# Gates turned by VectorE instead of TensorE, two banks emptied unweighed, and a GpSimd split held back

## The edit

- `combine_transpose` on TensorE and `combine_columns` on ScalarE go. `turn_combine` on VectorE transposes the gates in blocks of 32 by 32 after `combine_weights`; `combine_t` becomes 128 x 64, and four transfers of 32 partitions each store it. The loads wait for all four.
- The second group's bank is also emptied unweighed (at unit 15) and weighed from the copy; the first five groups are weighed at units 20, 21, 23, 24, 25 instead of 19, 20, 21, 23, 24. The second product of group 5 waits for that emptying and not for the weighing.
- GpSimd's `split_low(1, 0)` waits for seven of the eight normalised token tiles; the wait for all eight behind it goes. On TensorE the fifth unit's pass with low weights moves behind the transposes and `second_product(0)`.
- `sine_arguments` on GpSimd moves ahead of `add_group(0)`.

```diff
--- before.py
+++ after.py
@@ -42,7 +42,7 @@
 H_READY = (2, 3)
 LOGITS_AT = 11
 ROUTE_AT = 9
-EVACUATE_AT = 8
+EVACUATE_AT = (8, 15)
 STATS_AT = 0
 TIME_AT = 1
 TIME_RSTD_AT = 2
@@ -52,13 +52,12 @@
 H_AT = 5
 PREFILL = 4
 EXP_AT = 12
-COMBINE_T_AT = 16
 MASKS_AT = 14
 SINES_AT = 7 * FC
 SWAP_AT = UNITS - 12
 HALVES = (slice(0, T // 2), slice(T // 2, T))
 HIGH_BY_DVE = 3
-FIRST_WEIGHED = {19: 0, 20: 1, 21: 2, 23: 3, 24: 4}
+FIRST_WEIGHED = {20: 0, 21: 1, 23: 2, 24: 3, 25: 4}
 AHEAD_TO = 8
 WEIGH_AT = 2
 
@@ -200,7 +199,7 @@
         gates = sb("gates", r3)
         combine = sb("combine", [P, E, B * TT])
         red = sb("red", [P, 6, B * TT])
-        combine_t = sb("combine_t", [E * B * TT, P])
+        combine_t = sb("combine_t", [P, E * B * TT])
         combine_dram = nc.dram_tensor("combine_dram", (E, B * T), F32, kind="Internal").ap()
 
         z_ps = [ctx.enter_context(nc.psum_tensor(f"z_ps{i}", [P, T], F32)) for i in range(NZ)]
@@ -213,7 +212,6 @@
         beta_ps = z_ps[1]
         last_ps = (o_ps[-1], o_ps[1])
         logits_ps = o_all[:, 3, HALF:HALF + B * TT * 32]
-        combine_ps = o_ps[0]
 
 
         x_loaded = [sem(f"x_loaded{b}") for b in range(B)]
@@ -254,12 +252,11 @@
         router_ready = sem("router_ready")
         logits_ready = sem("logits_ready")
         logits_turned = sem("logits_turned")
-        first_evacuated = sem("first_evacuated")
+        evacuated = sem("evacuated")
         shifted_ready = sem("shifted_ready")
         e_prob_ready = sem("e_prob_ready")
         rank_ready = sem("rank_ready")
         combine_ready = sem("combine_ready")
-        combine_t_ps = sem("combine_t_ps")
         combine_t_ready = sem("combine_t_ready")
         angles_ready = sem("angles_ready")
         sines_ready = sem("sines_ready")
@@ -319,9 +316,11 @@
                 load_w(e)
 
             sp.wait_ge(combine_t_ready, 1)
-            sp.dma_start(combine_dram.rearrange("e (j p) -> (e j) p", p=P), combine_t[:, :])\
-                .then_inc(combine_stored, 16)
-            sp.wait_ge(combine_stored, 16)
+            by_blocks = combine_dram.rearrange("e (j q i) -> (e j) q i", q=4, i=32).rearrange("(c r) q i -> r q c i", r=32)
+            for q in range(4):
+                sp.dma_start(by_blocks[:, q], combine_t[32 * q:32 * (q + 1), :].rearrange("p (c i) -> p c i", i=32))\
+                    .then_inc(combine_stored, 16)
+            sp.wait_ge(combine_stored, 4 * 16)
 
             def load_combine(e, tokens, loaded):
                 sp.dma_start(combine_all[:, e, tokens],
@@ -492,8 +491,8 @@
             copy_high(0, 0)
             split_low(0, 0)
             split_low(0, 1)
+            pool.wait_ge(xn_by_dve, B * TT - 1)
             split_low(1, 0)
-            pool.wait_ge(xn_by_dve, B * TT)
             copy_high(1, 1)
             split_low(1, 1)
             split_expert(2)
@@ -513,12 +512,12 @@
             split_expert(3)
             pool.wait_ge(combine_ready, 1)
             split_expert(4)
+            sine_arguments()
             add_group(0)
             add_group(1)
             split_expert(5)
             add_group(2)
             add_group(3)
-            sine_arguments()
             add_group(4)
             add_group(5)
             split_expert(6)
@@ -632,10 +631,6 @@
                 act.wait_ge(shifted_ready, 1)
                 nc.scalar.activation(e_prob[:, :, :], shifted[:, :, :], ACT.Exp).then_inc(e_prob_ready, 1)
 
-            def combine_columns():
-                act.wait_ge(combine_t_ps, 1)
-                nc.scalar.copy(combine_t[:, :], combine_ps[0:E * B * TT, 0:P]).then_inc(combine_t_ready, 1)
-
             def sines():
 
                 act.wait_ge(angles_ready, 1)
@@ -649,8 +644,6 @@
                     time_exp(1)
                 if u == EXP_AT:
                     exponentials()
-                elif u == COMBINE_T_AT:
-                    combine_columns()
                 elif u == SINES_AT:
                     sines()
 
@@ -872,6 +865,11 @@
                 nc.vector.tensor_tensor(combine[:, :, :].rearrange("p e j -> p j e"), gates[:, :, :], over(5),
                                         ALU.mult).then_inc(combine_ready, 1)
 
+            def turn_combine():
+                dve.wait_ge(combine_ready, 1)
+                nc.vector.transpose(combine_t[:, :], combine[:, :, :].rearrange("p e j -> p (e j)"))\
+                    .then_inc(combine_t_ready, 1)
+
             def split_unit(u):
 
                 dve.wait_ge(hid_ready, u + 1)
@@ -884,16 +882,16 @@
                 nc.vector.tensor_tensor(hid_lo[u % NH][:, :], hid, hid_hi[u % NH][:, :].bitcast(F32),
                                         ALU.subtract).then_inc(lo_ready, 1)
 
-            def evacuate_first():
-
-                dve.wait_ge(unit_done, FC)
-                nc.vector.tensor_scalar(weighted[0][:, :], o_ps[0], b2_cols[:, 0:1], None, ALU.add)\
-                    .then_inc(first_evacuated, 1)
-
-            def weigh_first():
-                dve.wait_ge(cb_loaded[0], 16)
-                dve.wait_ge(first_evacuated, 1)
-                nc.vector.tensor_tensor(weighted[0][:, :], weighted[0][:, :], combine_all[:, 0, 0:T], ALU.mult)\
+            def evacuate(g):
+
+                dve.wait_ge(unit_done, (g + 1) * FC)
+                nc.vector.tensor_scalar(weighted[g][:, :], o_ps[g], b2_cols[:, g:g + 1], None, ALU.add)\
+                    .then_inc(evacuated, 1)
+
+            def weigh_evacuated(g):
+                dve.wait_ge(cb_loaded[g], 16)
+                dve.wait_ge(evacuated, g + 1)
+                nc.vector.tensor_tensor(weighted[g][:, :], weighted[g][:, :], combine_all[:, g, 0:T], ALU.mult)\
                     .then_inc(weighted_ready, 1)
 
             def weigh_group(g):
@@ -927,8 +925,8 @@
                     affine_of(h_hi[:, 1], xn_t[1], 1, h_hi_ready)
                 elif u == H_AT:
                     affine_of(h_all[:, 1], xn_t[1], 1, h_ready)
-                if u == EVACUATE_AT:
-                    evacuate_first()
+                if u in EVACUATE_AT:
+                    evacuate(EVACUATE_AT.index(u))
                 elif u == ROUTE_AT:
                     turn_logits()
                     shift_logits()
@@ -940,10 +938,11 @@
                     second_choice()
                 elif u == ROUTE_AT + 4:
                     combine_weights()
+                    turn_combine()
                 elif u == MASKS_AT:
                     feature_masks()
-                if FIRST_WEIGHED.get(u) == 0:
-                    weigh_first()
+                if FIRST_WEIGHED.get(u) in (0, 1):
+                    weigh_evacuated(FIRST_WEIGHED[u])
                 elif u in FIRST_WEIGHED:
                     weigh_group(FIRST_WEIGHED[u])
                 elif u % FC == WEIGH_AT and u // FC > 5:
@@ -1081,8 +1080,11 @@
                 pe.wait_ge(w_hi_by_act, 2)
                 mm(z, w_hi[e][:, cols], h_hi[:, 0], True, False)
                 mm(z, w_hi[e][:, cols], h_lo[:, 0], False, False)
+
+            def fifth_unit_low_weights():
+                e = group_parts(PREFILL // FC)[0]
                 pe.wait_ge(w_lo_ready, 2 * e + 1)
-                mm(z, w_lo[e][:, cols], h_hi[:, 0], False, True).then_inc(z_ready, 1)
+                mm(z_of(PREFILL), w_lo[e][:, 0:P], h_hi[:, 0], False, True).then_inc(z_ready, 1)
 
             def second_product(u):
 
@@ -1091,11 +1093,12 @@
                 if c == 0:
                     if g < FIRST or g >= GP and b == 0:
                         pe.wait_ge(w_lo_ready, 2 * e + 2)
-                    if g > NO:
+                    if g == NO + 1:
+                        pe.wait_ge(evacuated, 2)
+                    elif g > NO:
                         pe.wait_ge(weighted_ready, g - NO + 1)
                     elif g == NO:
-                        pe.wait_ge(first_evacuated, 1)
-                        pe.wait_ge(combine_t_ready, 1)
+                        pe.wait_ge(evacuated, 1)
                     elif g == 0:
                         pe.wait_ge(h_ready, H_READY[0])
                     elif g == 1:
@@ -1147,18 +1150,13 @@
                                (q, n) == (0, 0), (q, n) == (3, 1))
                 m.then_inc(logits_ready, 1)
 
-            def combine_transpose():
-                pe.wait_ge(combine_ready, 1)
-                pe.wait_ge(first_evacuated, 1)
-                transposed(combine_ps[0:E * B * TT, 0:P], combine[:, :, :].rearrange("p e j -> p (e j)"))\
-                    .then_inc(combine_t_ps, 1)
-
             first_high_passes()
             for u in range(PREFILL):
                 low_pass(u)
             fifth_unit()
             transpose_tokens(1, range(TT))
             second_product(0)
+            fifth_unit_low_weights()
             for u in range(PREFILL + 1, UNITS):
                 high_passes(u)
                 low_pass(u)
@@ -1171,8 +1169,6 @@
                         second_product(u - LEAD)
                     else:
```

(2 more changed lines are left out.)

## What the kernel has to compute

```python
# x: (2, 512, 128); E = 8 experts, FF = 512, TOPK = 2; float32 throughout
h = layernorm(x) * ln_g + ln_b
h_norm = (h - h.mean(1)) * rsqrt(h.var(1) + 1e-8)            # over the 512 tokens
gamma, beta = split(sty)                                     # small nets on subj_emb[subject_ids]
h = h_norm * (softplus(gamma) + 1e-8) + beta
probs = softmax(h_flat @ router_w)
gates, idx = top_k(probs, 2); gates = gates / gates.sum(-1)
combine = zeros(N, E).at[arange(N), idx].add(gates)          # 1024 tokens x 8 experts
hid  = relu(einsum('nd,edf->nef', h_flat, exp_w1) + exp_b1)
eout = einsum('nef,efd->ned', hid, exp_w2) + exp_b2
y = einsum('ned,ne->nd', eout, combine)
out = rotate_pairs(x + y, theta, phi)                        # by cos and sin, per batch entry
```

## Where the time went without the edit

| What | Before |
|---|---|
| Time, median of 3 runs | 109.04 us (105.98 to 110.4) |
| Time of the profiled execution | 106.14 us |
| Span of the profiled execution | 104.3 us |
| Granted clock of TensorE | 0.998 |
| Busy TensorE | 100.2 us (96%), 456 matmuls |
| Busy VectorE, ScalarE, GpSimd | 80.9, 81.3, 73.8 us |
| Chain that ended last | PE 85%, DVE 9%, issue 2%, ACT 1% |
| GpSimd's longest wait (`w_hi`, for `combine` of VectorE) | 6.6 us |

### Profiler output for the unedited kernel

One profiled execution on the slowest core, in us unless ns is written; L12 is line 12 of the kernel. 1 busy time (PEld: TensorE's weight loads), 2 busy tenths in 40 slices (PEclk: granted clock), 3 DMA queues, 4 the chain that ended last, 5 costly groups with the idle time before them and its releaser, 6 DMA issues.

```text
span 104.3 us, 1602 instructions
## 1 busy us (share of the span) xinstructions
PE 100.2 (96%) x456; PEld 78.9 (76%) x456; DVE 80.9 (78%) x181; ACT 81.3 (78%) x146; POOL 73.8 (71%) x111
## 2 busy tenths in 40 slices
PE   6999899999999999999999999999999999999990
PEld 2354767888887788888888888888888888888980
DVE  1689999998699958987918894959687759979950
ACT  4137899999799889999799969796969699983231
POOL 6879369949600863999789999798998999804310
PEclk9999999999999999999999999999999999999999
DMA  2898999100000038999400000000000000200003
GB/s 76 224 350 241 415 419 366 60 6 0 3 0 0 13 100 257 273 406 423 157 3 0 0 0 3 0 0 0 6 0 0 0 0 0 101 3 0 0 0 101
DMA packets 4232, 10.44 MB, mean 100 GB/s; under 512 B 576, under 2 KB 1408, under 8 KB 4224
## 3 DMA queue, kind: packets, MB, share of 16 engines
q1 hardware_dynamic: 3968, 10.22, 27.6%
q10 hardware_dynamic: 192, 0.13, 0.4%
q0 software_dynamic: 64, 0.00, 0.4%
HBM read 9.80 MB, written 0.56 MB: 99 GB/s over the span
## 4 chain that ended last, share of the span: by engine, by line
PE 85%; DVE 9%; issue 2%; ACT 1%; DVEq 0%
PE z_ps L994 44%; PE o_all L994 41%; DVE hid_lo L884 2%; PE o_all L997 1%; DVE red L828 1%; DVE t_stats L723 1%; DVE mask L831 1%; DVE logits_sb L838 1%; ACT h_hi L573 1%; DVE pick L831 0%; DVE logits_t L836 0%; ACT out_sb L666 0%; ACT out_sb L668 0%; DVE combine L872 0%; DVE t_s L739 0%
## 5 line engine op out<-in xcount | busy, mean ns | idle before, releaser
L884 DVE TENSOR_TENSOR hid_lo<-z_ps,hid_hi 128x512 fp32r<-128x512 f32 x59 | 40.2, 688 | 12.8 <-ACT z_ps L628 12.1
L626 ACT ACTIVATE hid_hi<-z_ps,packed 128x512 fp32r<-128x512 f32 x52 | 36.4, 700 | 8.8 <-PE z_ps L994 5.5
L628 ACT ACTIVATE z_ps<-z_ps,packed 128x512 f32<-128x512 f32 x59 | 39.2, 667 | 0.7
L994 PE MATMUL z_ps<-h_hi,w_hi 128*128 128x512 f32 x63 | 24.2, 392 | 0.4 <-ACT h_hi L573 0.4
L994 PE MATMUL z_ps<-h_hi,w_lo 128*128 128x512 f32 x63 | 24.1, 389 | 0.0
L994 PE MATMUL z_ps<-h_lo,w_hi 128*128 128x512 f32 x63 | 24.1, 389 | 0.0
L994 PE MATMUL o_all<-hid_lo,w_hi 128*128 128x512 f32 x60 | 23.5, 392 | 0.0
L994 PE MATMUL o_all<-hid_hi,w_hi 128*128 128x512 f32 x60 | 23.4, 391 | 0.0
L994 PE MATMUL o_all<-hid_hi,w_lo 128*128 128x512 f32 x60 | 23.3, 389 | 0.0
L400 POOL TENSOR_TENSOR w_lo<-w_raw,w_hi 128x512 fp32r<-128x512 f32 x16 | 20.7, 1291 | 3.0 <-ACT w_hi L606 1.8
L487 POOL TENSOR_TENSOR y_sum<-y_sum,weighted 128x512 f32<-128x512 f32 x14 | 18.1, 1294 | 5.9 <-DVE weighted L896 2.6
(11 more groups left out here) (167 smaller groups left out, 100.8 us busy)
## 6 DMA issues: line engine op xcount, KB each, us to landing
w_raw<-exp_w_dram SPq DMA_DIRECT2D x8, 512.0 KB, 10.2
combine_all<-combine_dram SPq DMA_DIRECT2D x5, 512.0 KB, 8.7
combine_all<-combine_dram SPq DMA_DIRECT2D x6, 256.0 KB, 4.9
y_sum<-x_features_dram SPq DMA_DIRECT2D x1, 512.0 KB, 9.3
x_tok<-x_tokens_dram SPq DMA_DIRECT2D x2, 128.0 KB, 2.3
x_tok<-x_tokens_dram SPq DMA_DIRECT2D x1, 256.0 KB, 5.2
out_dram<-out_sb SPq DMA_DIRECT2D x1, 256.0 KB, 2.0
packed<-params_dram SPq DMA_DIRECT2D x1, 248.0 KB, 4.3
```

Of the source, the lines that this page charges most:

```text
L626: nc.scalar.activation(hid_hi[u % NH][:, :], z_of(u), ACT.Relu, bias=bias)\
L628: nc.scalar.activation(z_of(u), z_of(u), ACT.Relu, bias=bias)\
L884: nc.vector.tensor_tensor(hid_lo[u % NH][:, :], hid, hid_hi[u % NH][:, :].bitcast(F32), ALU.subtract).then_inc(lo_ready, 1)
L994: return nc.tensor.matmul(o, l, r, start=start, stop=stop)
```

## Expected

The prediction took TensorE, busy 100.2 of 104.3 us, as the bound; 0.4 us at the start plus 0.4 at the gates' transpose gave 0.8 off the median, and leaning to fast runs 107.8 us, between 104.9 and 109.6.

## Measured

The kernel now needs 0.5% less time.

| What | Before | Changed |
|---|---|---|
| Time, median of 24 runs each | 106.39 us | 105.75 us |
| Ratio to before | | 0.995, 95% interval 0.9935 to 0.9965 |
| Span of a profiled execution | 104.3 us | 103.9 us |
| Busy TensorE | 100.2 us | 99.9 us |
| Busy VectorE | 80.9 us | 81.5 us |

The change saves 0.5%, 0.53 us. The median of before is now 106.39 us, over 24 runs, and not the 109.04 us of the first three. Some executions of either kernel (5 of 24 before, 8 of 24 changed) come out more than 1.5% above its fastest, and the ratios and the 0.53 us leave them out (the medians in the table, of all runs, differ by 0.64 us). In the first profiled execution of the changed kernel (span 106.8 us) the first low pass started 3 us later than before, so the profile shown here is that of the same kernel taken once more.

What follows compares the result with a forecast made beforehand.

Steps and rivals of the forecast that it cites:

- TensorE's unbroken stream: From 34.6 us TensorE's chain of waits is all matmuls; only cuts there or in few earlier waits save time.
- The stall at the start: Normalising the second batch entry: four tiles take about 1.1 us instead of 2.00, 0.9 less; TensorE gains 0.4 us.
- TensorE's wait for the first unit's low part: At the low half of the first unit: the 0.23 us wait shrinks, but by then ScalarE's ReLU sets the pace.
- what is added lies off the path: VectorE's 0.3 us transpose and 0.74 us emptying, and three more 0.49 us issues on the queue, lie off the path.
- its way to a slower kernel: VectorE at units 13 to 17, or gate stores, late: TensorE waits 1 to 3 us, 111 us; over 2% slower: 0.10.
- The missing transpose: Between two matmuls 0.85 us apart, TensorE's transpose of the gates and its wait go, saving 0.39 us.
- The emptying: One added emptying of 0.74 us on VectorE, said to lie off the path.
- the later gates: Gates arrive about 0.6 us later in the stream's time; weighing that began at 40.08 us moves back one unit, 1.36 us.
- The sine arguments: On GpSimd: the sine arguments, 3 us, fill a wait.
- The level: Predicted time 107.8 us: median 2.9 us above the profiled run, less 0.8, leaning a little to the fast runs.
- The sum: Span: 104.3 less 0.4 (start) and 0.4 (gates' transpose) gives 103.5 us, 0.8% less.

## Looking back

### Why the prediction was right in its direction and too large in its size

**The main cause.** The change saves 0.53 us of 106.39. TensorE works through 64 units, and the second product of each needs a low part of the hidden values that VectorE subtracts. Its stream, from the first pass with the low part of the tokens to the last matmul, took 88.75 us before and 88.28 after. Two things are taken out of it: the transpose of the gates with its wait, 0.40 us, and a stall at the start, 0.38 us by unit 8. Of these 0.78 us, 0.47 are left at the last matmul. 0.13 us are given back at the second product of unit 5 and 0.14 us at that of unit 14, where TensorE, now early, waits for VectorE's low part; the rest, 0.04 us, went in steps too small to place. With VectorE's own transpose of the gates moved behind unit 14's low part the second wait vanished and the stream fell to 88.08 us.

**What bounds the kernel.** The prediction took TensorE's unbroken stream as the bound and counted only what leaves it. The bound was right, though not all that left it was saved: the stream became 0.47 us shorter and the span 0.4 us.

**The stall at the start.** It said that one tile of VectorE's normalising (1229 ns, the others 342) stood until a GpSimd subtraction was over, and that holding GpSimd back would save 0.9 us there and 0.4 us of TensorE. Right up to unit 8: the four tiles fell from 2.00 to 1.12 us, and TensorE was 0.38 us ahead. With the hold alone taken out, the 1.2 us tile came back. It also said that TensorE's wait for the first unit's low part would shrink from 0.23 us; it grew to 0.44, as TensorE came to it earlier. The Trainium skill says in "SBUF — State Buffer", section "Who interferes with whom", that VectorE and GpSimd share a pair of ports, that `tensor_scalar` can take it in a two-port mode, and that the engine that comes second blocks for the whole of the other's instruction. The trace agrees: in the kernel before the tile began 0.15 us into a subtraction of 1.29 us and ended 0.09 us after it.

**The step that failed** is the sentence that what is added lies off the path, on a VectorE "which runs ahead of TensorE there and has gaps behind". The gaps behind are no help to an instruction that stands in front of one that TensorE wants. The low part of unit 14 had 0.57 us of slack before; TensorE took some 0.6 us by coming earlier, and the low part came 0.14 us later, with VectorE's transpose (0.25 us) in front of it; with the transpose behind it, it came 0.19 us earlier than before. The prediction had this only as its way to a slower kernel, with 1 to 3 us, and put nothing for it in its sum; it is a wait of 0.28 us that costs 0.14. The same holds for the 0.4 us of the start: they shrank to 0.25 at the next place where VectorE was just in time.

**The missing transpose** was put at 0.39 us and measured as 0.40: the step around it fell from 1.76 to 1.36 us. Right in gross, 0.26 us net.

**The emptying and the later gates.** The 0.74 us emptying on VectorE was said to cost TensorE nothing. Right: with only the first bank emptied unweighed, TensorE's wait at unit 14 and the units up to 20 stood as with both, to 0.03 us. The gates were said to come about 0.6 us later: the first of their loads was issued 3.11 us after the gates were ready and 2.57 before, 0.54 us more. Nothing waited for them, thanks to the second emptying; without it TensorE stood 0.42 us ahead of group 5 (units 20 to 23). The sine arguments were said to fill a wait of GpSimd. They do: they run from 38.29 to 41.72 us, and before, GpSimd stood idle for 2.62 us ahead of its first addition at 40.85. What their move is worth by itself no run shows.

**The level.** This is the other term that was mis-sized. The sum was 0.8 us, and the forecast 107.8 us, which is 1.2 us (1.1%) below the 109.04 of before, where 0.5% were measured. The 0.4 us beyond the sum have no source in the kernel; they come from leaning towards the faster of three very unequal runs. With 24 runs before was 106.39 us, so the 109.04 on which the forecast stood was not typical. That the measured 105.75 lies between the stated 104.9 and 109.6 says little for the mechanism, since that range is nine times as wide as the saving. From the profiled execution (106.14 us) and the sum of 0.8 us it would have been 105.3.

### What to carry to other kernels

When an engine's stream is the bound, each cut in it makes it arrive earlier everywhere behind, so the cut is worth no more than the smallest slack of what it consumes further on, plus what that producer comes earlier itself. Read that slack (when the producer's instruction ends, when the consumer loads it) for every hand-over behind the cut, and subtract the work that the change puts ahead of that producer. A small new instruction on a half-idle engine belongs behind the next result that the bound engine wants, not ahead of it: one place further on here took 0.2 us off the stream, some 40% of the change's own 0.47, though the time alone (0.13 us) does not resolve it.

### What the runs showed of the hardware

- VectorE and GpSimd held each other up in another place too. The weighing from the unweighed copy reads two tiles outside the banks; the first one took 0.68 us, the second met an addition of GpSimd and took 1.25 us. Beside the first, a tiny GpSimd instruction that started just behind it took 0.71 us, where the same instruction took 0.20 in the kernel before. A subtraction that reads a bank ran its usual 0.69 us beside the same addition. The timeline of the changed kernel:

```profile
40.98 0.68 DVE L894 TENSOR_TENSOR weighted<-weighted,combine_all 128x512 f32<-128x512 f32 x1
41.01 0.71 POOL L429 TENSOR_SCALAR ang<-ang 128x4 f32<-128x4 f32 x1
...
41.73 0.69 DVE L882 TENSOR_TENSOR hid_lo<-z_ps,hid_hi 128x512 fp32r<-128x512 f32 x1
41.74 1.29 POOL L486 TENSOR_TENSOR y_sum<-y_sum,weighted 128x512 f32<-128x512 f32 x1
...
42.34 1.25 DVE L894 TENSOR_TENSOR weighted<-weighted,combine_all 128x512 f32<-128x512 f32 x1
```

The same section of the Trainium skill's "SBUF — State Buffer" has VectorE instructions with two inputs in SBUF contend with GpSimd's reads, and those with at most one, outside the two-port modes, not. The trace agrees: 1.25 us with two such inputs beside the addition, 0.69 us with one.
- At units 5 and 14 the wait cost TensorE less than the idle time that the profile gives, and mostly behind it. The weight load came late, after 0.25 and 0.28 us idle. The matmul with these weights started 0.23 and 0.25 us after the one before it, as good as in step, and the next matmul 0.33 and 0.34 us later, where the step is 0.23.
- Four stores of 8 KB in pieces of 128 bytes landed in 1.5 us each (median) and took 0.44 us each to issue; the one of 32 KB before landed in 1.8 us and took 0.49 to issue. Four in place of one cost 1.26 us of issue, of which 0.46 came back, as only VectorE's transpose and no longer TensorE's and a ScalarE copy stood between the gates and the first issue (0.31 us, before 0.77).
